# All tiles of h ahead of the counts, with GpSimd making part of the source one-hots

## The edit

Tiles 7 to 9 of h leave the count loop and are computed before it; the last two go to PSUM banks 6 and 7. TensorE turns the next tile ahead of a product; the degrees come before the work on group limits. ScalarE loads the table of the square root first and does copies and upper parts before its place batches, of which it has seven instead of nine; GpSimd makes 24 places, VectorE 80 instead of 88. The upper and lower parts of tiles 6 to 9 follow groups 0 to 3 on ScalarE and VectorE.

```diff
--- before.py
+++ after.py
@@ -42,10 +42,10 @@
 ND = NP // DB
 PER = P // DB
 DEG_PART = 80
-ACT_HOT = 72
+ACT_HOT = 56
+POOL_HOT = 24
 ACT_BATCH = 8
 DVE_PARTS = 5
-PE_EARLY = 7
 KD = D // P
 EX = 8
 TOP = 2
@@ -247,6 +247,7 @@
         apart_made = sem("apart_made")
         stat_act = sem("stat_act")
         stat_dve = sem("stat_dve")
+        stat_pool = sem("stat_pool")
         dve = sem("dve")
         var_made = sem("var_made")
         root_made = sem("root_made")
@@ -287,7 +288,7 @@
 
 
         LG_BANKS = (1, 0, 2)
-        H_BANKS = (2, 3, 4, 5, 2, 3, 4, 5, 4, 5)
+        H_BANKS = (2, 3, 4, 5, 2, 3, 4, 5, 6, 7)
         GROUPS = [(0, 512), (512, 1024), (1024, NP)]
         bank = lambda i: ps[:, i, :]
         flat = ps[:, :, :].rearrange("p b n -> p (b n)")
@@ -395,6 +396,11 @@
             step(pool.iota(pad_row[:, :], pattern=[[0, 1]], base=N + 1, channel_multiplier=1,
                            allow_small_or_imprecise_dtypes=True))
 
+            pool.wait_ge(key_made, 1)
+            for q in range(ET - POOL_HOT, ET):
+                f = pool.tensor_scalar(stat_s[:, q, :], iota[:, 0:P], nslo[:, q:q + 1], 0.0, ALU.add, ALU.is_equal)
+            f.then_inc(stat_pool, 1)
+
             all_rows_stored(pool)
             pool.wait_ge(zero_out, 32)
             pool.wait_ge(cw_stored, 32)
@@ -423,21 +429,16 @@
                     pe.wait_ge(xnT_made, t - 1)
                 transposes(t, xn[:, t % 2, :], bank(6 + t % 2)).then_inc(xnT_ps, 1)
 
-            def h_quarter(t, k):
-                if k == 0:
-                    if t == 0:
-                        pe.wait_ge(w1_in, 16)
-                    pe.wait_ge(xnT_made, t + 1)
-                    free = [s for s in range(t) if H_BANKS[s] == H_BANKS[t]]
-                    if free:
-                        pe.wait_ge(hhi_made, free[-1] + 1)
-                        pe.wait_ge(hlo_made, free[-1] + 1)
-                return pe.matmul(bank(H_BANKS[t]), xnT[:, t % 2, k, :], Wg[:, k, :],
-                                 start=(k == 0), stop=(k == KD - 1))
-
             def h_tile(t):
+                if t == 0:
+                    pe.wait_ge(w1_in, 16)
+                pe.wait_ge(xnT_made, t + 1)
+                free = [s for s in range(t) if H_BANKS[s] == H_BANKS[t]]
+                if free:
+                    pe.wait_ge(hhi_made, free[-1] + 1)
+                    pe.wait_ge(hlo_made, free[-1] + 1)
                 for k in range(KD):
-                    mm = h_quarter(t, k)
+                    mm = pe.matmul(bank(H_BANKS[t]), xnT[:, t % 2, k, :], Wg[:, k, :], start=(k == 0), stop=(k == KD - 1))
                 mm.then_inc(h_ps, 1)
 
             def degrees(part, a, b):
@@ -454,16 +455,12 @@
             pe.transpose(bank(1)[0:ET - P, P:2 * P], dst_f[:, P:ET], ident[:, :]).then_inc(dstT_ps, 1)
 
             turn_x(0)
+            turn_x(1)
             h_tile(0)
-            turn_x(1)
-            h_tile(1)
             degrees(0, 0, DEG_PART)
             turn_x(2)
+            h_tile(1)
             h_tile(2)
-            pe.wait_ge(used_made, 1)
-            pe.transpose(bank(1)[0:2 * NB, 0:P], used[:, 0, 1:3, :].rearrange("p q b -> p (q b)"), ident[:, :])
-            pe.transpose(bank(1)[0:2 * NB, P:ET], used[0:ET - P, 1, 1:3, :].rearrange("p q b -> p (q b)"),
-                         ident[0:ET - P, 0:ET - P]).then_inc(usedT_ps, 1)
             degrees(1, DEG_PART, ET).then_inc(deg_ps, 1)
 
 
@@ -476,18 +473,29 @@
             mm.then_inc(spread_ps, 1)
             turn_x(3)
             h_tile(3)
+            turn_x(4)
+            h_tile(4)
+            turn_x(5)
+            pe.wait_ge(used_made, 1)
+            pe.transpose(bank(1)[0:2 * NB, 0:P], used[:, 0, 1:3, :].rearrange("p q b -> p (q b)"), ident[:, :])
+            pe.transpose(bank(1)[0:2 * NB, P:ET], used[0:ET - P, 1, 1:3, :].rearrange("p q b -> p (q b)"),
+                         ident[0:ET - P, 0:ET - P]).then_inc(usedT_ps, 1)
+            h_tile(5)
+            turn_x(6)
             pe.wait_ge(lim_made, 1)
             pe.matmul(bank(1)[0:1, 0:2 * NB], lim[:, :], ident[0:2 * NB, 0:2 * NB], start=True, stop=True)\
               .then_inc(limT_ps, 1)
+            turn_x(7)
+            h_tile(6)
             pe.wait_ge(dis_made, 1)
             pe.wait_ge(ranges_made, 1)
             pe.matmul(bank(1)[0:1, 0:1], many_b[:, :], ones_b[:, 0:1], start=True, stop=True)\
               .then_inc(many_summed, 1)
-            for t in range(4, PE_EARLY):
-                turn_x(t)
-                h_tile(t)
-            for t in (PE_EARLY, PE_EARLY + 1):
-                turn_x(t)
+            turn_x(8)
+            h_tile(7)
+            turn_x(9)
+            h_tile(8)
+            h_tile(9)
 
 
             n_hot = pe.alloc_register("pe_hot")
@@ -496,8 +504,7 @@
             pe.wait_ge(many_found, 1)
             pe.wait_ge(stat_act, ACT_HOT // ACT_BATCH)
             pe.wait_ge(stat_dve, DVE_PARTS)
-            pe.wait_ge(hhi_made, 2)
-            pe.wait_ge(hlo_made, 2)
+            pe.wait_ge(stat_pool, 1)
             pe.wait_ge(pool_made, 18)
             for j in range(EG):
                 pe.sem_inc(hot_free[j], 1)
@@ -509,8 +516,9 @@
 
                 left, right = bank(2 * (b % 2)), bank(2 * (b % 2) + 1)
                 if b == 1:
-                    pe.wait_ge(hhi_made, PE_EARLY - 1)
-                    pe.wait_ge(hlo_made, PE_EARLY - 1)
+
+                    pe.wait_ge(hhi_made, 6)
+                    pe.wait_ge(hlo_made, 6)
                 if b >= 2:
                     pe.wait_ge(ct_made, b - 1)
                 t, r = b * B // P, b % (P // B)
@@ -534,14 +542,6 @@
                 pe.matmul(left[:, 0:1], eye_b[:, :], zero_b[:, :], start=False, stop=True, skip_group_check=True)
                 pe.matmul(right[:, 0:1], eye_b[:, :], zero_b[:, :], start=False, stop=True,
                           skip_group_check=True).then_inc(counts_ps, 1)
-                late = PE_EARLY + b // 2
-                if late < NT:
-                    for k in range(KD // 2):
-                        mm = h_quarter(late, KD // 2 * (b % 2) + k)
-                    if b % 2 == 1:
-                        mm.then_inc(h_ps, 1)
-                    elif late + 2 < NT:
-                        turn_x(late + 2)
 
             large = pe.value_load(many_i[0:1, 0:1], min_val=0, max_val=1)
 
@@ -667,38 +667,37 @@
                 act.activation(hhi[:, t, :], bank(H_BANKS[t]), ACT.Copy, scale=dis[:, t:t + 1])\
                    .then_inc(hhi_made, 1)
 
+            act.preload_act_table(ACT.Sqrt)
             act.wait_ge(pool_made, 1)
             source_places(0)
             root(1, sd[:, 0:3], mv[:, 0:3, 1])
+            source_places(1)
             copy_xT(0)
-            source_places(1)
             copy_xT(1)
             source_places(2)
             copy_xT(2)
             source_places(3)
+            source_places(4)
             root(2, sd[:, 3:6], mv[:, 3:6, 1])
             root(3, sdd[:, :], t4[:, 3, :])
             copy_xT(3)
             act.wait_ge(dis_made, 1)
             upper_h(0)
-            source_places(4)
             upper_h(1)
             copy_xT(4)
-            root(4, sd[:, 6:9], mv[:, 6:9, 1])
-            source_places(5)
             upper_h(2)
             copy_xT(5)
+            root(4, sd[:, 6:9], mv[:, 6:9, 1])
             upper_h(3)
-            root(5, sd[:, 9:10], mv[:, 9:10, 1])
-            source_places(6)
+            source_places(5)
             copy_xT(6)
             upper_h(4)
-            source_places(7)
+            root(5, sd[:, 9:10], mv[:, 9:10, 1])
             copy_xT(7)
+            source_places(6)
             upper_h(5)
-            source_places(8)
             copy_xT(8)
-            upper_h(6)
+            copy_xT(9)
 
             act.wait_ge(many_found, 1)
             large = act.value_load(many_i[0:1, 0:1], min_val=0, max_val=1)
@@ -710,12 +709,8 @@
                     act.activation(to[:, :, :, b * B:(b + 1) * B],
                                    ps[:, 2 * (b % 2):2 * (b % 2) + 2, 0:HOTW // 2]
                                    .rearrange("p q (k n) -> p q k n", n=B), ACT.Copy).then_inc(ct_made, 1)
-                    late = PE_EARLY + b // 2
-                    if late < NT:
-                        if b % 2 == 1:
-                            upper_h(late)
-                        elif late + 2 < NT:
-                            copy_xT(late + 2)
+                    if b < NT - 6:
+                        upper_h(6 + b)
 
             with act.If(large != 0):
                 counts_out(CTx)
@@ -815,7 +810,7 @@
                 one_hot(hot_blk, iota[:, 0:ND], dhi_f, a, b).then_inc(deg_hot_made, 1)
 
             def source_places(i):
-                n = ET - ACT_HOT
+                n = ET - ACT_HOT - POOL_HOT
                 one_hot(stat_s, iota[:, 0:P], slo_f, ACT_HOT + n * i // DVE_PARTS,
                         ACT_HOT + n * (i + 1) // DVE_PARTS).then_inc(stat_dve, 1)
 
@@ -889,16 +884,13 @@
```

(46 more changed lines are left out.)

## The computation

```python
def gcn(x, src, dst, W, b, n):          # self-loops are added to src and dst
    h = x @ W
    deg = segment_sum(ones, dst, n)
    dis = where(deg > 0, rsqrt(deg), 0)
    msg = h[src] * (dis[src] * dis[dst])[:, None]
    return segment_sum(msg, dst, n) + b

# x: (1250, 512) f32; src, dst: 20000 int32, dst sorted; W1, W2: 512 x 512
y = layernorm(x)
x = x + gcn(relu(gcn(y, src, dst, W1, b1, n)), src, dst, W2, b2, n)
x = x + moe(layernorm(x))   # 8 experts, top 2, silu(h1) * h2, hidden width 1024
```

## Baseline

| what | value |
|---|---|
| time, median of 3 (lowest, highest) | 776.9 us (775.08, 777.89) |
| the profiled execution: its own time, its span | 777.02 us, 775.2 us |
| busy: TensorE, VectorE, ScalarE, GpSimd | 707.8, 484.8, 265.9, 102.2 us |
| count products, TensorE (L530), 416 | 67.5 us busy, mean 309 ns |
| one-hots of the loop, VectorE (L949), 208 | 66.8 us busy, mean 381 ns |
| products with W1 (L435), 80 | 41.1 us, mean 654 ns |
| upper parts of h, ScalarE (L667), 10 | mean 683 ns |
| source places, ScalarE (L652, L655) | 72 at 390 ns and 9 at 1057 ns |
| source places, VectorE (L810), 88 in five parts | 7.7 and 4.8 us |
| clock granted in 60 to 80 us of the span | 0.83 |

### Profiler output for the unedited kernel

One profiled execution on the slowest core, in us unless ns is written; L12 is line 12 of the kernel. 1 busy time (PEld: TensorE's weight loads), 2 busy tenths in 40 slices (PEclk: granted clock), 3 DMA queues, 4 the chain that ended last, 5 costly groups with the idle time before them and its releaser, 6 DMA issues.

```text
span 775.2 us, 10826 instructions
## 1 busy us (share of the span) xinstructions
PE 707.8 (91%) x3555; PEld 542.7 (70%) x3555; DVE 484.8 (63%) x995; ACT 265.9 (34%) x379; POOL 102.2 (13%) x83
## 2 busy tenths in 40 slices
PE   3876999799999995779999999999999999999993
PEld 1533545488987883567888887788878788888882
DVE  6888779723328668765468468467777785365432
ACT  5574122233420112442144154144555552141121
POOL 3000000000000000222111222122222232111111
PEclk9998999989999996689999999999999999999997
DMA  6000010000008320722291491576675842242111
GB/s 237 2 0 0 1 38 18 2 1 1 1 2 332 142 97 24 276 65 41 54 376 44 117 343 21 192 264 224 225 256 193 294 154 41 49 169 42 27 27 28
DMA packets 22970, 85.66 MB, mean 110 GB/s; under 512 B 4458, under 2 KB 4714, under 8 KB 15760
## 3 DMA queue, kind: packets, MB, share of 16 engines
q1 hardware_dynamic: 17216, 71.62, 24.5%
q0 software_dynamic: 5712, 13.48, 9.0%
HBM read 72.85 MB, written 12.24 MB: 110 GB/s over the span
## 4 chain that ended last, share of the span: by engine, by line
PE 55%; DVE 2%; issue 0%; ACT 0%; DVEq 0%; POOL 0%; POOLq 0%; ACTq 0%
PE ps L1282 51%; PE ps L1262 5%; DVE wlo_a L1387 1%; POOL out L1221 0%; DVE xlo L1368 0%; DVE ysb L1375 0%; ACT xhi L1330 0%; ACT ysb L1326 0%; DVE a L1402 0%; ACT t L1341 0%; DVEq L1457 0%; DVEq L1177 0%; DVEq L1176 0%; DVEq L1373 0%; DVE row_i L1436 0%
## 5 line engine op out<-in xcount | busy, mean ns | idle before, releaser
L1282 PE MATMUL ps<-whi,xlo 128*128 128x512 f32 x384 | 108.6, 405 | 0.0
L1282 PE MATMUL ps<-whi,xhi 128*128 128x512 f32 x384 | 105.6, 397 | 0.7 <-ACT xhi L1330 0.7
L1343 ACT ACTIVATE ahi<-ps 128x512 fp32r<-128x512 f32 x48 | 28.8, 600 | 168.2 <-PE ps L1262 168.2
L1282 PEld LDWEIGHTS ps<-whi,xhi 128*128 128x128 f32 x384 | 72.7, 190 | 18.0 <-ACT xhi L1330 1.1
L1282 PEld LDWEIGHTS ps<-whi,xlo 128*128 128x128 f32 x384 | 71.6, 192 | 15.0
L949 DVE TENSOR_SCALAR hot<-iota,key 128x640 bf16<-128x640 f16 x208 | 66.8, 381 | 16.1 <-PE ps L530 12.0
L1387 DVE TENSOR_TENSOR wlo_a<-raw,whi 128x2048 fp32r<-128x2048 f32 x33 | 74.3, 2285 | 1.5 <-ACT whi L1335 1.4
L1228 POOL DMA_INDIRECT xg<-expert_inputs,next_i x25 | 40.5, 1618 | 260.2 <-DVE next_i L1382 260.2
L1282 PE MATMUL ps<-wlo_a,xhi 128*128 128x512 f32 x256 | 71.2, 400 | 0.0
L530 PE MATMUL ps<-hot,stat_s 128*128 128x320 bf16 x416 | 67.5, 309 | 3.1 <-issue 0.7
L1221 POOL DMA_INDIRECT out<-ysb,row_i x25 | 53.1, 2123 | 97.9 <-ACT ysb L1326 97.9
(11 more groups left out here) (211 smaller groups left out, 1031.1 us busy)
## 6 DMA issues: line engine op xcount, KB each, us to landing
raw<-in_wall SPq DMA_DIRECT2D x33, 1024.0 KB, 5.9
raw_b<-in_wall SPq DMA_DIRECT2D x15, 1024.0 KB, 6.1
bias<-in_fc1b SPq DMA_DIRECT2D x8, 1024.0 KB, 8.1
xres<-in_x SPq DMA_DIRECT2D x3, 768.0 KB, 6.3
expert_inputs<-xn SPq DMA_DIRECT2D x9, 256.0 KB, 2.3
out<-xres SPq DMA_DIRECT2D x9, 256.0 KB
Wg<-in_W SPq DMA_DIRECT2D x2, 1024.0 KB, 8.0
bias<-in_fc2b SPq DMA_DIRECT2D x8, 256.0 KB, 8.4
```

The costliest lines, as they stand in the source:

```text
L1282: mm = pe.matmul(o, l[:, k, :], w(e, c)[:, k, :], start=start and n == 0, stop=stop and n == len(steps) - 1)
```

## A guess before measuring

VectorE, ScalarE and TensorE take turns up to the counts; inside, TensorE and VectorE nearly tie. Start 2.7 us later minus 1.4 us shorter counts gives 1.3 us slower, plus part of 6.5 us clock loss: 779.5 us, range 775 to 785.

## Measured

New time over old: 1.0085, so slower.

| kernel | median, us | ratio to the kernel before, 95% interval |
|---|---|---|
| before | 775.07 (16 runs) | 1 |
| changed | 782.22 (16 runs) | 1.0085 (1.0070 to 1.0101) |

The change costs 0.85%, about 6.6 us. The profiled execution took 782.35 us with a span of 780.6 us, 5.4 us more than the span before.

A forecast was written before the change was run, and what follows sets the result against it.

The forecast's parts named there:

- The new wait: In the counts, VectorE's lower part of tile 6+b waits for ScalarE's upper part: four TensorE gaps of 2.8 us, 9.6 us.
- the sign: Whole kernel: 1.3 us slower with a warm clock; chance of slower 0.52, within 0.3% 0.31, faster 0.17.
- The start of the counts: Before the counts: last tile at 68 us, first count product at about 69.8 instead of 67.06 us, 2.7 us later.
- The idle times between turning a tile and its product: Before the counts: TensorE's 0.7 us bubbles between turn and product, which the new order was to overlap.
- The warm first group: First group of the counts: its 72 products gain 2.4 us from a warm clock, 11.6 instead of 14.02 us.
- The clock behind the gaps: Behind the four gaps in the counts: a fallen clock costs another 6.5 us if all do it; a part was taken.
- The sum: Whole kernel: start 2.7 us later, counts about 1.4 us shorter, so 1.3 us slower with a warm clock.
- VectorE setting the pace more often: Between the gaps in the counts: VectorE binds a little more, leaving the counts only about 1.4 us shorter; no separate size stated.

## Looking back

### Why the prediction was right, and where a term was off

The main cause of the slowdown is the order of the work on tiles 6 to 9 of h inside the first four groups of the count loop. VectorE makes the lower part of a tile right after a group, but ScalarE makes the upper part of that tile only after it has copied out that group's counts, and VectorE's next one-hots stand behind the lower part. TensorE waits 2.50, 2.50, 2.50 and 2.18 us for them. With the lower parts made one group later, and nothing else altered, the kernel took 769.63 us: its ratio to the kernel before is 0.9931 against 1.0085, 12 us less; in the traces the counts behind the first group took 61.1 us instead of 73.0. The same order put into the kernel before, with nothing else of the change, made that kernel 1.7% slower, 787.8 us.

- **The new wait.** The prediction found it in the program order, priced it from ScalarE's eviction and upper part and VectorE's lower part, and expected four gaps of 2.8 us. Four gaps of 2.2 to 2.5 us came. This step was right, and it carried the sign.
- **The start of the counts.** Expected 2.7 us later, measured 3.25 us later (67.06 to 70.31 us); three other traces of kernels that are the same up to there have it 4.1 to 4.4 us later, after a first tile of h of 5.9 to 6.1 instead of 5.12 us. The reason was half right: TensorE was done with its tiles at 66.45 us, not 68, and what it then waited for was VectorE's last places, ending at 68.34 us. With 16 of them moved to GpSimd, beside the later lower parts, they ended at 66.31 us and the counts began at 68.31 us. The idle times between turning a tile and its product, which the sum took as overlapped, stayed at 0.69, 0.69 and 0.44 us for three of the tiles.
- **The warm first group.** The step that gave the first group of 72 products 2.4 us from a warm clock failed: the group took 13.02 us in this trace, not 11.6, and 13.95 to 14.05 us in the three others, as against 14.02 us before, so no gain is shown. TensorE still idled 3.54 us in front of it and the clock fell. Where it idled 1.49 us, with those 16 places moved, the group took 11.67 us.
- **The clock behind the gaps.** The forecast was 1.3 us slower with a full clock and up to 6.5 us more if all four gaps lowered it (4 times 1.67 us is 6.7). The point of 779.5 us, 2.6 us over the kernel before, took only about a fifth of that, 1.3 us. This is the term that was mis-sized. Three gaps lowered the clock: the products of groups 1 to 3 took 6.22, 5.15 and 5.06 us where 5.16 us (with the later lower parts) and 3.86 us (before) are the full-speed times, 1.1 + 1.3 + 1.2 = 3.6 us. When 34 filler products ran in each gap, the clock stayed at 1.00 and the kernel took 779.16 us, ratio 1.0047, 2.9 us less. A long gap is not the only thing that goes ahead of a low clock: in the changed kernel a tile of h took 5.17 instead of 3.70 us behind waits of 0.80 and 0.69 us, among short products.
- **The sum.** The counts were to shorten by 1.4 us and grew by 2.5 us. The two clock terms, 1.4 us in the first group (13.02 against 11.6) and 3.6 us behind the gaps, are 5.0 us, more than the 3.9 us between the two numbers; the rest of the sum had been about 1 us too dear. That rest held about 3 us for VectorE setting the pace more often, for which no row was given. About that much came, by an estimate: behind the first group the kernel before took 69.5 us, 58.3 us without its half tiles and its turn, and the kernel with the later lower parts took 61.1 us. The direction, the likeliest outcome (slower) and the range of 775 to 785 us held at 782.22 us; the size came out at 6.6 us where 2.6 us was forecast.

The Trainium skill, page "TensorE: Matmul & The Clock Gate", section "HAM oscillation — how this bites in real kernels", describes a loop in which each wait between short bursts of products makes the next burst start at the lower rate, so that the cost is paid again each time. The trace agrees for three of the four gaps, and with shorter waits: those of the page's example are about 3 to 5 us, and here 2.50 us were enough. The granted clock, of 1.00 at 2.4 GHz and 0.50 at 1.2 GHz, averaged as below in the changed kernel, while it stayed at 1.00 where the gaps were filled.

```profile
84.00:88.00 4.00, 2.10 (x8) 1.12 (x9) 2.87 (x8) 0.69 (x2) 0.00 (x0) 0.64 0.00 0
...
96.00:100.00 4.00, 3.95 (x22) 2.25 (x20) 2.36 (x7) 0.06 (x1) 0.00 (x0) 0.65 0.00 0
```

In these rows (busy us and instructions of TensorE, its weight loads, VectorE, ScalarE and GpSimd, then the granted clock) the first stretch holds the end of TensorE's wait in front of group 1 and the start of that group; the second lies in the products of group 2, behind the wait in front of them.

Everything else of the change together is a gain: all of h ahead, the new orders before the counts and GpSimd's 24 places, with the lower parts one group later, gave a kernel 0.7% faster than the one before. Which of these parts gives how much was not measured.

### What to carry to other kernels

When an engine in a tight loop takes over a step whose input another engine makes, ask in which iteration that input is made; a producer and a consumer in the same iteration, with the loop's own work behind the consumer, form a chain through all three engines. One iteration of lag removes it (12 us of 782 here). Price such a wait with the clock behind it: filling the gaps with idle products gave back about 3 us without shortening the wait.

### What the runs showed of the hardware that was not expected

GpSimd's 24 places of 128x128 took 704 to 6612 ns each, with a median of 718. The line's busy time in the changed kernel by stretch (GpSimd's busy us, count, clock, DMA share, GB/s):

```profile
9.00:11.90 2.90, 2.80 (x4) 1.00 1.00 362
11.90:18.10 6.20, 6.20 (x2) 1.00 0.67 214
...
18.50:24.70 6.20, 6.20 (x2) 1.00 0.01 3
24.70:30.90 6.20, 6.20 (x10) 1.00 0.00 0
```

From 11.9 to 18.1 and from 18.5 to 24.7 us VectorE ran the degree one-hots, an operation with two inputs in SBUF, and GpSimd began only two places in each; right after, it began ten in the same time. DMA does not explain it, as its share was 0.67 in the first stretch and 0.01 in the second. VectorE lost nothing: its one-hots took 2813 and 3480 ns against 2812 and 3478 before. The Trainium skill, page "GPSIMD Engine Reference", section "8. Key points", says that GpSimd's SBUF interfaces are shared with VectorE and contend with its instructions that have two SBUF inputs. The trace agrees, and here GpSimd alone paid.

In the changed kernel the clock fell at each of the three gaps of 2.50 us, and not at that of 2.18 us, which 24 products in 3.97 us followed. The length of the gap alone does not decide: in the kernel before with the wait put in, 24 products took 5.15 us behind a gap of 2.19 us.
